# An index bound, without a report, on the gathers of the second graph attention layer

**Trace summary.** How to read it: one execution, slowest core, us unless ns; L and a number is a source line. 1 busy time by engine, 2 the same in 40 slices (tenths; PEclk the granted TensorE clock), 3 DMA queues, 4 the chain that set the end, 5 groups by cost and what they waited for, 6 DMA issues and landing times.

```text
span 3050.4 us, 38610 instructions
## 1 busy us (share of the span) xinstructions
PE 1638.3 (54%) x9026; PEld 1384.7 (45%) x9026; DVE 1760.4 (58%) x9832; ACT 1067.2 (35%) x2433; POOL 2196.5 (72%) x2313
## 2 busy tenths in 40 slices
PE   3766676676666666766634444444444444444443
PEld 1545555464555554545523443433434334334343
DVE  3877777787787777877724434344344344443443
ACT  3666655665666666656420001000010010000100
POOL 2777777777777777777747777777777777777774
PEclk8787887887877877887756666666666666666666
DMA  8666666666666666666312222222222222222222
GB/s 321 245 251 219 234 240 239 220 228 254 231 218 242 247 225 220 239 251 222 83 33 56 58 57 58 57 56 58 57 56 58 57 57 56 57 58 57 57 56 40
DMA packets 113111, 436.31 MB, mean 143 GB/s; under 512 B 41008, under 2 KB 57648, under 8 KB 96560
## 3 DMA queue, kind: packets, MB, share of 16 engines
q1 hardware_dynamic: 39216, 281.36, 23.7%
q0 software_dynamic: 73728, 153.50, 21.4%
HBM read 426.18 MB, written 8.52 MB: 143 GB/s over the span
## 4 chain that ended last, share of the span: by engine, by line
POOL 31%; DVE 28%; issue 22%; PE 13%; DMA 3%; ACT 1%; DVEq 1%; POOLq 0%; SPq 0%; ACTq 0%
POOL keys L525 29%; DVE prod L881 5%; PE ps_y L1215 4%; DVE cand L748 3%; DVE found L758 2%; PE ps_code L1143 2%; DVE cols L756 2%; DVE cand L758 2%; DVE codes L756 2%; DMA keys<-wh_rows,idx 2%; PE ps_score L1169 2%; POOL keys L497 2%; PE ps_spill L1183 2%; DVE prod L894 1%; DMA adj_sb<-in_adj_dram 1%
## 5 line engine op out<-in xcount | busy, mean ns | idle before, releaser
L525 POOL DMA_INDIRECT keys<-wh_rows,idx x1152 | 1096.7, 952 | 385.1 <-issue 344.4
L497 POOL DMA_INDIRECT keys<-in_L_gnn_ks_dram,idx x960 | 916.3, 954 | 377.6 <-issue 273.9
L1215 PE MATMUL ps_y<-keys,ident 128*128 128x128 f32 x1920 | 370.9, 381 | 343.1 <-DVE keys L1076 343.1
L1215 PEld LDWEIGHTS ps_y<-keys,ident 128*128 128x128 f32 x1920 | 358.8, 292 | 358.8 <-DVE keys L1076 186.5
L543 ACT ACTIVATE hit<-adj_sb 128x8192 bf16<-128x8192 int32 x64 | 449.2, 7020 | 44.9 <-DMA adj_sb<-in_adj_dram 44.9
L1034 DVE TENSOR_TENSOR spread<-slot_hot,keys 128x100 f32<-128x100 f32 x192 | 39.5, 261 | 620.6 <-DMA keys<-wh_rows,idx 620.6
L1169 PE MATMUL ps_score<-spread,to_row 128*128 128x25 f32 (+1 forms) x768 | 150.2, 345 | 382.3 <-DVE spread L1034 343.7
L1215 PE MATMUL ps_y<-weighed,ident 128*128 128x128 f32 x1920 | 321.7, 346 | 8.0 <-ACT weighed L601 8.0
L1215 PEld LDWEIGHTS ps_y<-weighed,ident 128*128 128x128 f32 x1920 | 321.3, 265 | 9.4 <-ACT weighed L601 9.3
L1169 PEld LDWEIGHTS ps_score<-spread,to_row 128*128 128x128 f32 x768 | 128.5, 248 | 428.2 <-DVE spread L1034 359.0
L596 ACT ACTIVATE weighed<-keys,prob 128x128 f32<-128x128 f32 x960 | 293.1, 391 | 3.5
(11 more groups left out here) (140 smaller groups left out, 3039.3 us busy)
## 6 DMA issues: line engine op xcount, KB each, us to landing
adj_sb<-in_adj_dram SPq DMA_DIRECT2D x128, 2048.0 KB
keys<-in_L_gnn_ks_dram,idx POOLq DMA_INDIRECT x1152, 2.6
keys<-wh_rows,idx POOLq DMA_INDIRECT x1152
wh_rows<-wh_sb SPq DMA_DIRECT2D x64, 66.0 KB
out_dram<-x SPq DMA_DIRECT2D x64, 64.0 KB, 1.7
weighed<-in_L_gnn_a_dram SPq DMA_DIRECT2D x1, 128.0 KB, 4.4
w_ext<-in_L_gnn_W_dram SPq DMA_DIRECT2D x1, 64.0 KB, 1.8
x_sb<-in_x_dram SPq DMA_DIRECT2D x1, 0.5 KB, 21.4
```

Source lines behind the costliest of these rows:

```text
L497: pool.indirect_dma_start(out=keys[:, b, s, 0:D], out_offset=None, in_=ks, in_offset=bass.IndirectOffsetOnAxis(ap=idx[:, b, s:s + 1], axis ...
L525: pool.indirect_dma_start(out=keys[:, b, s, :], out_offset=None, in_=wh_dram, in_offset=bass.IndirectOffsetOnAxis(ap=idx[:, b, s:s + 1], a ...
L1215: mm(ps_y[:, 0:D], ident[:, :], rows[:, s, 0:D], start=(s == 0), stop=False)
```

**Old kernel.**

- median of 3 runs: 3056.19 us (3055.61 to 3057.75)
- profiled execution: 3052.23 us
- its span: 3050.4 us
- GpSimd busy: 2196.5 us (72%)
- VectorE busy: 1760.4 us (58%)
- TensorE busy: 1638.3 us (54%)
- ScalarE busy: 1067.2 us (35%)
- mean granted clock of TensorE: 0.721
- first and last gather of layer 1 start at: 1576.36 us, 3022.84 us

**Reference program.**

```python
# x (8192,128) f32, adj (8192,8192) i32, ks (8192,128), W (128,128), a (1,4,64)
# layer 0: keys and values are the rows of ks
scores = leaky_relu(einsum('nd,md->nm', x, ks), 0.2)
attn = softmax(where(adj > 0, scores, NEG_BIG), axis=1)
x = layernorm(x + einsum('nm,md->nd', attn, ks))
# layer 1: keys and values are the rows of Wh, 4 heads of 32
Wh = (x @ W).reshape(N, 4, 32)
e = s_src[:, None, :] + s_dst[None, :, :]      # per head, from Wh and a
e = where(adj > 0, where(e >= 0, e, 0.2 * e), NEG_INF)
h = einsum('ijh,jhd->ihd', softmax(e, axis=1), Wh)
out = layernorm(x + elu(h.reshape(N, 128)))
```

**Patch.** Each of the 18 gathers of a tile in layer 1 gets an upper bound for its indices, 8191, and the flag that an index above it isn't reported as an error. The 18 gathers of a tile in layer 0 keep their form. All indices of this data lie within the bound, so that the same rows are moved.

```diff
                     for s in range(GATHERS):
                         pool.indirect_dma_start(
                             out=keys[:, b, s, :], out_offset=None, in_=wh_dram,
-                            in_offset=bass.IndirectOffsetOnAxis(ap=idx[:, b, s:s + 1], axis=0)).then_inc(gathered2[b], 16)
+                            in_offset=bass.IndirectOffsetOnAxis(ap=idx[:, b, s:s + 1], axis=0), bounds_check=N - 1, oob_is_err=False).then_inc(gathered2[b], 16)
```

**Predicted.** GpSimd's gathers were taken to bound layer 1. With the register write hidden and layer 0 unchanged, 1152 x 0.030 = 35 us on top of the 3050.4 us span led to a predicted 3090 us, between 3005 and 3180 us.

**Outcome.** New time over old: 1.0219, so slower.

The kernel with the bound takes 3125.77 us (median of 4 runs, 3123.48 to 3127.17), and the kernel before took 3056.97 us beside it (3055.61 to 3059.3). The ratio is 1.0219, with a 95% interval of 1.0206 to 1.0231.

A forecast was written before the change was run, and what follows sets the result against it.

The forecast's parts named there:

- GpSimd bounds layer 1, and each nanosecond of a gather moves the end by 1.15 us: Layer 1: 1152 gathers of about 1.25 us on GpSimd make 1440 us of the 3050.4 us span.
- One reading beside it: Layer 1's two 400 us windows: VectorE is the next busiest engine after GpSimd, working 42 to 43% of that time.
- A register write for the bound would be hidden: Layer 1's gathers: writing the bound's register was expected to leave the 0.30 us gap between gathers as it is.
- Comparing with the bound adds 30 ns, somewhere between 20 and 75: Layer 1's gathers: GpSimd compares 128 indices inside the 944 ns, 2 to 8% more busy time, likeliest 35 us in all.
- The strongest way to the other side: Layer 1's gathers: quiet form some 40 ns shorter than an existing reported check, 46 us less, about 3010 us; faster 0.28.

**Why the prediction had the side right and the size wrong.**

- **Main cause, as measured.** A gather with an index bound keeps GpSimd 56 ns longer (median 944 to 1000 ns; mean 952 to 1012 ns). Layer 1 issues 1152 of them one after the other, 0.30 us apart before as after, so their busy time grew from 1096.7 to 1165.7 us, and the kernel by 68.8 us (3056.97 to 3125.77). The 56 ns make 64.5 us of it; the rest is in gathers that exceed the median, with 30 of over 1.2 us instead of 8. With the flag alone and no bound it took 3054.37 us beside 3055.11 us for the kernel before: no bound, no loss.

- **"GpSimd bounds layer 1, and each nanosecond of a gather moves the end by 1.15 us": right.** 1152 x 60 ns = 69 us of busy time came out as 68.8 us. The gap of 0.30 us stayed, VectorE took the rest as a longer wait for rows (620.6 to 683.8 us), and two windows of 400 us held 304 and 305 gathers instead of 320 and 319. One reading beside it was off and changed nothing: the next busiest engine in these windows was TensorE with 178 and 172 us of 400, and not VectorE with 172 and 169.

- **"A register write for the bound would be hidden": right.** There is one for each gather, 29 ns long. With the register written once for all gathers, the 1152 writes went away and the kernel still took 3120.99 us, 1.0213 times the kernel before (1.0219 with them). The sequencer runs ahead of the engine, by 2.3 us or more from the third tile on and by about 16 us at a tile's end, so what it does between two gathers has time enough.

- **"Comparing with the bound adds 30 ns, somewhere between 20 and 75": this is the step that failed.** It was an estimate with no row behind it. It is 56 ns in the median and 60 in the mean, double the likeliest value, and the forecast of 34 us more (3090 us) came out at half of the 68.8 us. That 60 ns and 3125.77 us lie inside the 20 to 75 ns and the 3005 to 3180 us owes something to their width: 20 to 75 ns give 3079 to 3143 us, and nothing in the prediction leads up to 3180 us, which would be 108 ns a gather.

- **The reason given for that term was wrong too.** It was thought of as work on 128 indices. In a kernel with both sizes, the bound added 53 ns to gathers of 128 rows (944 to 997) and 52 ns to gathers of 64 rows (903 to 955), where a price per index would have been 28 ns. Up to 15 ns of the 52 may belong to the place of these gathers, right behind one of another form, but in the main it is a step paid once per instruction. The Trainium skill, DMA: Bandwidth & Descriptors, section "SWDGE vs HWDGE vs iDMA", says that the descriptors of DMAs issued from GpSimd are computed by software on its cores. The traces fit that: an option of the instruction that moves no byte more keeps GpSimd busy 56 ns longer. What the software does in those ns is not shown here.

- **The strongest way to the other side, "without a bound there is already a reported check, and the quiet form is shorter by 40 ns": did not happen.** A part of it exists. With the bound and the report left on, the kernel took 3140.2 us and the median gather 1010 ns, so being quiet saves 10 ns in the median and 15 in the mean (1027 to 1012 ns). But a gather with both a bound and a report is longer than one without a bound (944 ns), so there was no such check to be made cheaper; the flag without a bound left all 1152 gathers at 952 ns in the mean.

- **Where the bound stands decides what it costs.** The same 1152 bounds on layer 0's gathers added about the same busy time (67.8 us), but only 28.2 us to the kernel (3083.25 beside 3055.01 us), as GpSimd there waited for VectorE's indices part of the time, and its idle time ahead of the first 15 gathers of each tile fell by 34.4 us. With the bound on every second gather of layer 1 the kernel took 42.3 us more, and the gathers' busy time grew by 41.5 us. The 576 gathers with a bound make 35.5 us of that; the other 6.0 us are in the gathers without one, among which are 23 of over 1.2 us.

**What to carry to other kernels.**

If indirect DMAs of GpSimd follow each other without a wait, count them: each is about 1.25 us here for 128 rows of 528 bytes, and what an option adds to the instruction is multiplied by their number. Leave the bound off where the indices are known to be valid (here 60 ns each); where one is needed and indices outside it can be ignored, take it without the report (10 to 15 ns less), and keep it off the layer in which GpSimd sets the pace. In every run here all indices lay within the bound, so nothing is shown of what an index outside it costs or does. A register written ahead of each gather is not worth writing once instead when the sequencer is well ahead.

**What the runs showed of the hardware that was not expected.**

- The length of a gather hardly depends on how many rows it fetches: 903 ns for 64 rows and 944 ns for 128, so that halving the rows saves 4%. Fewer gathers with more rows each would thus look cheaper, but the gathers here already fetch a row for each of the 128 partitions, and no run fetched more at once. The Trainium skill, DMA: Bandwidth & Descriptors, section "Anatomy of one DMA — SWDGE (gpsimd) path", gives such a DMA a fixed part of about 2.0 us and a part of bytes / 436e9 seconds; by that the estimate is 0.08 us for 64 rows of 528 bytes more, and 2.08 and 2.16 us for 64 and 128 rows in all. The medians from issue to landing here, 2.4 us for 64 rows and 2.5 for 128 without a bound, fit that shape and lie 0.3 us above its level.
- Giving or leaving out the flag makes a difference only beside a bound: 0 without one, 10 ns in the median with one.
- A few gathers are 0.3 to 0.4 us longer than their neighbours (1.38 us at 2425.53 us after the change). They and lesser delays lift the mean by 12 ns over the median where all gathers are bounded and by 8 ns where none is. In layer 1 after the change 29 of the 30 over 1.2 us overlap VectorE's L835 or L836, two instructions of 0.5 and 0.6 us in the mean over 128x384 numbers, and with the register written once for all gathers 33 of 33 overlap the same two. Before the change it is 5 of 8. Whether VectorE's work is the cause was not tested.
